# A convolution, attention and expert kernel: index gathers woven with the scatters, part of the index comparison moved into the routing loop, two loops reordered

## What was changed

In the convolution stage the group statistics stand ahead of the second transpose on VectorE, the products of the means and variances stand one round later, and the squares of the deviations are taken by ScalarE in place of three steps of VectorE; the variance product adds the squares and the channel variances in PSUM. In the routing loop TensorE takes the next image's gate products ahead of the first down product and the table's transposes behind the next turns; ScalarE takes its SiLU ahead of the normalised tile, and the table last. The comparison of 112 of the 128 tiles stands in the last pass but one, the rest in the last pass; `le`, `xgT`, `gate_s` and `actT` have memory of their own. GpSimd's gathers of table rows and of token rows are interleaved, in groups of four, and 12 of the 32 stand between the scatters, of which 8 belong to this stage. The last group of slots is worked out behind the fourth expert, and TensorE waits for the down weights only at its first down product. A constant of the last stage is renamed throughout, which is not shown.

```diff
@@ -293,16 +292,26 @@
+            def squares(b):
+                act.wait_ge(neg_ok, b + 1)
+                if later(b):
+                    act.wait_ge(gvar, b)
+                for h in range(HALVES):
+                    act.activation(g_sq[:, h:h + 1], g_mv[:, h, 0:1], ACT.Square, bias=g_neg[:, h:h + 1]).then_inc(sq_ok, 1)
+
             def body(b, k, s):
...
                         tokens(b - 2, k - 1, s, r)
+                    if r == 1 and exists(b, 1):
+                        squares(b + 1)
                     if r < 2 and exists(b, -3):
...
+            squares(0)
             normalise(0, 0, 0)
@@ -316,23 +325,19 @@
                 dve.wait_ge(x_in[s][h], 16 * k + 16)
+                if later(b):
+                    dve.wait_ge(gvar, b)
                 for c in range(2):
...
-            def deviations(b):
+            def negated(b):
                 dve.wait_ge(gmean, b + 1)
...
                     dve.wait_ge(shift_ok, b)
-                dve.tensor_scalar(g_neg[:, :], ps_g[:, 0:HALVES], -1.0, None, ALU.mult).then_inc(dev_ok, 1)
-                dve.wait_ge(dev_ok, 3 * b + 1)
-                dve.tensor_tensor(g_dev[:, :], g_mv[:, :, 0], g_neg[:, :], ALU.add).then_inc(dev_ok, 1)
-                dve.wait_ge(dev_ok, 3 * b + 2)
-                dve.tensor_tensor(g_dev[:, :], g_dev[:, :], g_dev[:, :], ALU.mult).then_inc(dev_ok, 1)
-                dve.wait_ge(dev_ok, 3 * b + 3)
-                dve.tensor_tensor(g_sq[:, :], g_dev[:, :], g_mv[:, :, 1], ALU.add).then_inc(sq_ok, 1)
+                dve.tensor_scalar(g_neg[:, :], ps_g[:, 0:HALVES], -1.0, None, ALU.mult).then_inc(neg_ok, 1)
@@ -365,15 +370,15 @@
             def body(b, k, s):
-                if exists(b, -1):
-                    turn(b - 1, 1 - s, 1)
                 if exists(b, 1):
...
                 if exists(b, -1):
+                    turn(b - 1, 1 - s, 1)
+                if exists(b, -1):
                     turn(b - 1, 1 - s, 2)
                 if exists(b, 1):
-                    deviations(b + 1)
+                    negated(b + 1)
                 if exists(b, -2):
@@ -390,7 +395,7 @@
                 statistics(0, 0, 0, h)
-            deviations(0)
+            negated(0)
             variance(0)
@@ -403,8 +408,9 @@
             def group_variances(b):
-                pe.wait_ge(sq_ok, b + 1)
-                pe.matmul(ps_g[:, HALVES:2 * HALVES], gavg[:, :], g_sq[:, :], start=True, stop=True).then_inc(gvar, 1)
+                pe.wait_ge(sq_ok, 2 * b + 2)
+                pe.matmul(ps_g[:, HALVES:2 * HALVES], gavg[:, :], g_sq[:, :], start=True, stop=False)
+                pe.matmul(ps_g[:, HALVES:2 * HALVES], gavg[:, :], g_mv[:, :, 1], start=False, stop=True).then_inc(gvar, 1)
@@ -444,9 +450,9 @@
                         tokens(b - 2, s, r // 2)
-                    if r == 1 and exists(b, 1):
+                    if r == 2 and exists(b, 1):
                         group_means(b + 1)
-                    if r == 5 and exists(b, 1):
+                    if r == 6 and exists(b, 1):
                         group_variances(b + 1)
@@ -1822,7 +1828,9 @@
-        le = xT[:, 0].rearrange("p k t -> p (k t)")
+        le = sb("le", [P, ALL_TILES * EXPERTS])
+        tile_early = sb("tile_early", [P, EXPERTS])
+        tile_late = sb("tile_late", [P, EXPERTS])
         tile_of = sb("tile_of", [P, EXPERTS])
@@ -1835,10 +1843,9 @@
         xg = xn[:, :, :, :].rearrange("p s i f -> p (s i) f")
-        free = xT[:, 1].rearrange("p k t -> p (k t)")
-        xgT = free[:, 0:4 * P].rearrange("p (s k t) -> p s k t", s=2, k=HALVES)
-        gate_s = free[:, 4 * P:6 * P].rearrange("p (s t) -> p s t", s=2)
-        actT = free[:, 6 * P:8 * P].rearrange("p (s t) -> p s t", s=2)
+        xgT = sb("xgT", [P, 2, HALVES, P])
+        gate_s = sb("gate_s", [P, 2, P])
+        actT = sb("actT", [P, 2, P])
         zero = sb("zero", [P, C])
@@ -2049,26 +2057,43 @@
             pool.wait_ge(xn_ok, TILES * B)
-            for e in range(EXPERTS):
+
+            def find(e):
                 pool.indirect_dma_start(found[:, e].rearrange("p a t -> p (a t)"), None, route_tab[:, :],
...
+            def gather(e):
+                if e % PER_GROUP == 0:
+                    pool.wait_ge(read_ok, e // PER_GROUP + 1)
+                pool.indirect_dma_start(xg[:, e, :], None, xn2_rows[:, :],
+                                        bass.IndirectOffsetOnAxis(read_u[:, e:e + 1], 0)).then_inc(xg_in[e // PER_GROUP], 16)
+
+            def scatter(e):
+                if e % PER_GROUP == 0:
+                    pool.wait_ge(write_ok, e // PER_GROUP + 1)
+                pool.wait_ge(y_ok, e + 1)
+                er.scatter(pool, t2_rows, e)
+
+            def four(what, g):
+                for e in range(PER_GROUP * g, PER_GROUP * (g + 1)):
+                    what(e)
+
+            four(find, 0)
+            four(find, 1)
             for s in range(2):
...
             pool.wait_ge(turned, 4 * B)
-            for g in range(BATCHES_OF):
-                pool.wait_ge(read_ok, g + 1)
-                for e in range(PER_GROUP * g, PER_GROUP * (g + 1)):
-                    pool.indirect_dma_start(xg[:, e, :], None, xn2_rows[:, :],
-                                            bass.IndirectOffsetOnAxis(read_u[:, e:e + 1], 0)).then_inc(xg_in[g], 16)
-
-            pool.wait_ge(write_ok, BATCHES_OF)
-            pool.wait_ge(zero_out, 16)
+            four(gather, 0)
+            four(find, 2)
+            four(gather, 1)
             pool.wait_ge(half_out, 16 * B)
+            between = ([(find, e) for e in range(3 * PER_GROUP, 4 * PER_GROUP)]
+                       + [(gather, e) for e in range(2 * PER_GROUP, 4 * PER_GROUP)])
             for e in range(SCATTERS_FIRST):
-                pool.wait_ge(y_ok, e + 1)
-                er.scatter(pool, t2_rows, e)
+                scatter(e)
+                for what, other in between[2 * e:2 * e + 2]:
+                    what(other)
@@ -2133,21 +2158,21 @@
                 for g in range(SHARED_CHUNKS):
+                    half_gate(b, g)
                     if plus(b, 3):
                         normal_tiles(1 - s, 2 * g, 2 * g + 1)
-                    half_gate(b, g)
+                    half_act_high(b, g)
                     if plus(b, 3):
                         normal_tiles(1 - s, 2 * g + 1, 2 * g + 2)
-                    half_act_high(b, g)
                 if plus(b, 2):
...
                     half_high(b + 1, 1 - s)
-                table(b)
                 if plus(b, 2):
...
                     columns(b + 2, s, 3)
+                table(b)
@@ -2313,15 +2338,47 @@
                 half_act_low(b, 3)
+                if isinstance(b, int) and b == B - 1:
+                    first_rows()
                 if plus(b, 4):
...
                 half_rows(b, 0)
+                if isinstance(b, int) and b == B - 2:
+                    early_rows()
                 if plus(b, 4):
...
                 half_rows(b, 1)
+
+            EARLY = (B - 2) * TILES
+
+            def early_rows():
+                dve.wait_ge(kept_ok, 3 * (B - 2))
+                dve.tensor_scalar(le[:, 0:EARLY * EXPERTS], cum[:, 0:EARLY, :].rearrange("p i e -> p (i e)"), slot[:, :], None,
+                                  ALU.is_le).then_inc(early_ok, 1)
+                dve.wait_ge(early_ok, 1)
+                dve.tensor_reduce(tile_early[:, :], le[:, 0:EARLY * EXPERTS].rearrange("p (i e) -> p e i", e=EXPERTS), AX.X,
+                                  ALU.add).then_inc(early_ok, 1)
+
+            def first_rows():
+                dve.wait_ge(kept_ok, 3 * B)
+                dve.tensor_scalar(le[:, EARLY * EXPERTS:], cum[:, EARLY:, :].rearrange("p i e -> p (i e)"), slot[:, :], None,
+                                  ALU.is_le).then_inc(step, 1)
+                dve.tensor_scalar(slot_1[:, :], slot[:, :], 1.0, None, ALU.add).then_inc(step, 1)
+                dve.wait_ge(step, 2)
+                dve.tensor_reduce(tile_late[:, :], le[:, EARLY * EXPERTS:].rearrange("p (i e) -> p e i", e=EXPERTS), AX.X,
+                                  ALU.add).then_inc(early_ok, 1)
+                dve.wait_ge(early_ok, 3)
+                dve.tensor_tensor(tile_of[:, :], tile_early[:, :], tile_late[:, :], ALU.add).then_inc(step, 1)
+                dve.wait_ge(step, 3)
+                dve.tensor_scalar(tile_in[:, :], tile_of[:, :], float(ALL_TILES - 1), None, ALU.min).then_inc(step, 1)
+                dve.wait_ge(step, 4)
+                dve.scalar_tensor_tensor(out=row_f[:, :], in0=tile_in[:, :], scalar=float(EXPERTS), in1=expert[:, :],
+                                         op0=ALU.mult, op1=ALU.add).then_inc(step, 1)
+                dve.wait_ge(step, 5)
+                dve.tensor_copy(row_u[:, :], row_f[:, :]).then_inc(row_ok, 1)
@@ -2342,23 +2399,8 @@
-            dve.wait_ge(kept_ok, 3 * B)
-            dve.tensor_scalar(le[:, :], cum[:, :, :].rearrange("p i e -> p (i e)"), slot[:, :], None, ALU.is_le
```

(68 more changed lines are left out.)

## What the kernel has to compute

```python
x = x + conv3x3_grouped(group_norm(x, 32 groups))      # group norm: mean and variance of 8 channels x 1024
t = to_tokens(x)                                       # 16384 tokens x 256
t = t + attention(layer_norm(t))
h = layer_norm(t).reshape(-1, 256)
# t = t + ffn(h):
shared = silu(h @ gate_w) * (h @ up_w) @ down_w * sigmoid(h @ shared_gate_w)
probs = softmax(h @ gate_w_experts)                    # 16 experts
w, idx = top_k(probs, 8);  w = w / sum(w)
pos = running count of earlier tokens that chose the same expert
slot = minimum(pos, 128)                               # an expert takes its first 128 tokens
for each expert e, over the 128 tokens it took:
    y[token] += (silu(h @ Wg_e) * (h @ Wu_e)) @ Wd_e * w
out = y + shared
```

## Baseline

| what | value |
|---|---|
| time, median of 3 runs | 3622.78 us (3617.69 to 3663.96) |
| the profiled execution: its own time | 3629.39 us |
| the profiled execution: span | 3626.6 us |
| mean granted TensorE clock | 0.894 |
| PE (matmul) busy | 3048.7 us, 84% |
| DVE (VectorE) busy | 2187.3 us, 60% |
| ACT (ScalarE) busy | 1666.7 us, 46% |
| POOL (GpSimd) busy | 677.4 us, 19% |

### One profiled run, no edit

The page is one execution under the profiler, slowest core; times in us unless marked ns, Lnnn a source line. Parts: engine busy times, 40 slices in busy tenths (PEclk is TensorE's granted clock), DMA queues, the critical chain, the costliest instruction groups (busy, mean ns, idle before and its releaser), DMA issues. The chain is left out here.

```text
span 3626.6 us, 67506 instructions
## 1 busy us (share of the span) xinstructions
PE 3048.7 (84%) x20976; PEld 2420.6 (67%) x20976; DVE 2187.3 (60%) x7653; ACT 1666.7 (46%) x3029; POOL 677.4 (19%) x632
## 2 busy tenths in 40 slices
PE   7896789888888898888888988988856999955999
PEld 3333567677676776766776767767735787754888
DVE  4665576766766667667767667676635655542443
ACT  2444454535445455455455454453524555412343
POOL 4665020202202102012022022020121000032000
PEclk9888899988898899898999889998967999978999
DMA  4766442432323423323333234233206333133443
GB/s 140 226 202 188 108 126 70 104 87 84 94 83 80 111 77 97 92 87 95 95 90 89 76 86 112 71 84 95 78 7 212 119 126 121 65 93 81 160 138 105
DMA packets 277097, 385.63 MB, mean 106 GB/s; under 512 B 42704, under 2 KB 213856, under 8 KB 272736
## 3 DMA queue, kind: packets, MB, share of 16 engines
q1 hardware_dynamic: 266336, 358.76, 34.3%
q0 software_dynamic: 10496, 24.13, 2.8%
HBM read 149.75 MB, written 96.67 MB: 68 GB/s over the span
## 5 line engine op out<-in xcount | busy, mean ns | idle before, releaser
L1247 DVE CUSTOM_DVE_ANT_0 a_gain<-a_ps_sc,a_gain 128x256 f32<-128x256 f32 x2048 | 770.8, 421 | 340.7 <-ACT a_gain L1037 213.5
L1537 PE MATMUL a_ps_sc<-a_k_st,a_q_st 128*128 128x256 f32 x4096 | 823.2, 335 | 136.2 <-DVE a_mx L1247 110.7
L1037 ACT ACTIVATE a_gain<-a_ps_sc 128x512 f32<-128x512 f32 x1024 | 596.0, 599 | 508.1 <-PE a_ps_sc L1537 411.6
L1537 PEld LDWEIGHTS a_ps_sc<-a_k_st,a_q_st 128*128 128x128 f32 x4096 | 633.2, 214 | 280.6 <-DVE a_mx L1247 182.2
L907 POOL DMA_INDIRECT a_xr<-xn_tok,a_pick_row x80 | 77.7, 972 | 1686.6 <-DVE a_pick_row L1290 1602.2
L420 PE MATMUL f_ps_conv<-f_pad,f_w_all 32*32 32x512 f32 x4608 | 235.6, 699 | 11.7 <-DMA f_bias_t<-conv_b 9.8
L1604 PEld LDWEIGHTS a_ps_w<-a_probT,a_v_tok 128*128 128x128 f32 x1536 | 210.9, 221 | 16.2 <-issue 15.5
L1604 PE MATMUL a_ps_w<-a_probT,a_v_tok 128*128 128x128 f32 (+1 forms) x1536 | 217.1, 305 | 0.5 <-ACT a_probT L1068 0.5
L1582 PE MATMUL a_ps_w<-a_kT,a_q_bd 128*128 128x512 f32 (+1 forms) x384 | 188.8, 622 | 10.3 <-DVE a_q_bd L1300 7.1
L925 POOL TENSOR_SCALAR a_hot<-a_iota,a_pick_f 128x256 fp32r<-128x256 f32 (+1 forms) x160 | 180.7, 1144 | 1.4
L1247 DVE DVE_READ_ACCUMULATOR2_ANT a_mx<- 128x1 f32 x2048 | 169.1, 83 | 0.0
(11 more groups left out here) (274 smaller groups left out, 6748.7 us busy)
## 6 DMA issues: line engine op xcount, KB each, us to landing
a_q_st<-a_q_hi SPq DMA_DIRECT2D x256, 128.0 KB, 2.3
a_q_st<-a_q_lo SPq DMA_DIRECT2D x256, 128.0 KB, 2.3
f_xin<-x SPq DMA_DIRECT2D x32, 512.0 KB, 8.3
f_xres<-x SPq DMA_DIRECT2D x64, 256.0 KB, 4.7
t_tok<-f_t_sb SPq DMA_DIRECT2D x16, 1024.0 KB, 7.7
xn_tok<-f_xn_sb SPq DMA_DIRECT2D x16, 1024.0 KB, 4.5
a_xn<-xn_tok SPq DMA_DIRECT2D x16, 1024.0 KB, 5.5
a_k_st<-a_ks_hi SPq DMA_DIRECT2D x512, 32.0 KB, 2.0
```

The lines of the kernel that those rows point to most:

```text
L1037: act.activation(gain[:, u % 2].rearrange("p a s -> p (a s)"), ps_sc[:, u % 2, 1, :], ACT.Relu).then_inc(s_gain, 1)
L1247: ins = dve.tensor_tensor_reduce(gain[:, u % 2, j, :], ps_sc[:, u % 2, 0, HALF * j:HALF * j + HALF], gain[:, u % 2, j, :], 1.0, NEG, ALU.a ...
L1537: ins = pe.matmul(ps_sc[:, u % 2, part, HALF * j:HALF * j + HALF], q_st[:, s, P * i:P * i + P], k_st[:, s, j, HALF * part:HALF * part + HA ...
```

## On the chip

Faster: a run takes 2.7% less time than it did.

| what | before | after |
|---|---|---|
| time, median | 3630.55 us (4 runs, 3617.69 to 3663.96) | 3539.45 us (4 runs, 3517.89 to 3548.28) |
| the profiled execution: span | 3626.6 us | 3535.5 us |
| mean granted TensorE clock | 0.894 | 0.900 |
| PE (matmul) busy | 3048.7 us, 84% | 3034.9 us, 86% |
| DVE (VectorE) busy | 2187.3 us | 2138.2 us |

The ratio after to before is 0.9725, 95% interval 0.9668 to 0.9782: faster by over 2%. All ratios here are of the faster executions of each kernel, since some executions of any kernel run at a lower clock and take longer, while medians are of all executions, and one profiled execution, that of experiment 5, was of the slow kind.

The account below looks back on a forecast made before the run. TensorE was taken to bound the convolution stage and routing loop, GpSimd's queue the index phase. Gains of 25 + 22 + 18 = 65 us from 3622.8 gave 3558 us, with a range of 3532 to 3594 us.

Parts of the forecast that it names:

- The convolution stage: TensorE sets the pace; earlier statistics and later means remove nearly all of 37.5 us in 15 waits; 25 us counted.
- The squares on ScalarE: Convolution, slower side: they delay tokens and normalisation, TensorE waits some 4 us per image; with stretched scatters about 3650 us.
- the scale would arrive in time: Convolution: variance product a round later, but the scale also waits for the last transpose and residual; no loss.
- The routing loop: TensorE bound; next image's gate products, some 3.6 us, fill 16 waits (26.3 us) for the low half; 22 us counted.
- The index phase: GpSimd's queue sets the time; early comparison and interleaved gathers shorten the chain the shared stage waits for; 18 us counted.
- The first gather and first scatter: Index phase: first gather near 3199 us, not 3210.56; first scatter near 3224, not 3251.17, behind 20 gathers, not 32.
- eight scatters left for the next stage in place of ten: After the index phase: eight scatters follow, not ten, at some 4.6 us each; 9 us more gain.
- The end of the stage: Index phase: last experts wait for gathers woven between scatters, so the end comes near 3268 us, about 8.5 us earlier.

Follow-up runs that it names:

- experiment 5: The whole change, but with all 32 gathers again ahead of the first scatter and the comparison kept in the loop; ratio to the kernel before 0.9696 (0.9632 to 0.9760).

## Afterwards

### Why the prediction was wrong

The main cause of the outcome is the convolution stage: it ends 60.4 us earlier (332.4 to 272.0 us), two thirds of the 91.1 us. TensorE no longer stops for 2 us per image to wait for the group statistics (28.7 us in 14 waits), and it no longer runs at the lower clock behind these stops (a mean of 0.86 before, 1.00 after), which is the other half of the gain.

- **The outcome.** The prediction was a gain of 65 us to 3558 us, with a chance of 0.58 for a change within 2%. Measured were a gain of 91.1 us, 3539.45 us and a ratio of 0.9725 (0.9668 to 0.9782), which is faster by over 2%. The time lay inside the range of 3532 to 3594, but the outcome held likelier did not come.
- **The convolution stage, the step that failed.** It was rightly named as bound by TensorE, with 14 waits of 2.0 us to be had, and 25 us were counted; 60.4 came. The waits went, all of them. The lower clock behind a wait was put at nothing. Before, the clock between 60 and 260 us was 0.86, and behind one pause TensorE worked for some 7 us at 1.2 GHz; with the pauses gone it was 1.00. With the pauses of the old stage only filled, by three products whose result nothing reads, the clock was 1.00 too, and the stage ended 17.9 us earlier in spite of 14 us of added work. So the term of 25 us should have been near 29 for the waits and 32 for the clock. The Trainium skill, page "TensorE: Matmul & The Clock Gate", section "Part 1: The HAM clock gate", states that the clock has two levels and is set by how busy the engine has recently been. The convolution stage agrees, with 0.50 behind a pause (though not behind each) and 1.00 without them; the routing loop, below, does not.
- **The squares on ScalarE.** They were thought of only as a danger that holds up tokens and normalisation. The runs showed the opposite: with the order changed and VectorE's three steps kept, TensorE waited 16.8 us for the padded image and the stage ended at 292.3 us, not 272.0. The prediction's claim that the scale would arrive in time though the variance product stands a round later was right only with the squares on ScalarE.
- **The routing loop.** It was held to be bound by TensorE, which waited for the low half of the last product's input ahead of its down products; the next image's gate products were to fill that time. That was right: of 16 such waits (26.3 us) one is left. 22 us were counted, the stretch up to the last down product gave 15.4, and the loop's 15 passes 17.9. With the loop's old order put back alone the passes took 409.3 us and not 390.1. Here the clock worked the other way. With TensorE busy for 99.4% of the time it was granted 0.90, and 0.93 to 0.94 with the waits in place, so part of the gain was taken back. Why a fuller engine was granted less stays open.
- **The index phase.** GpSimd's chain of gathers and scatters was held to set the end, which it does: in all eight traces the span ends 300.8 to 303.4 us behind the start of the last scatter. 18 us were counted, 26.0 came. The first gather and first scatter were forecast well: 27 us earlier for the first scatter, 25.6 measured against the last down product. So was the gain of having eight scatters left for the next stage in place of ten: 9 us were forecast, and they took 32.7 us from first to last start and not 41.1. Mis-sized was what lies between. The end of the stage was put 8.5 us earlier, as the last experts would wait for their gathers; GpSimd's first scatter of the next stage went out 15.9 us earlier (62.6 in place of 78.5 us behind the last down product). Two gathers between scatters cost nothing there: eight scatters started 4.7 us apart, the same as six bare ones before (3251.17 to 3274.78 us). With the gathers all ahead of the scatters again, and the comparison still in the loop, 15.7 of the 26.0 us were lost in the one trace there is, up to 4.5 of them by a wait that this edit makes; so 10.3 to 14.8 us are the early comparison's.
- **Attention** has the same code in all these kernels, and took 10.5 us more in the trace after than before. No cause in the change was found for it: over eight traces the same code took 2194 to 2241 us, so these 10.5 us are within what an execution varies.

The terms as measured, 60.4 + 15.4 + 26.0 - 10.7 (attention and the stretch ahead of it), make the 91.1 us of the two spans. That the time fell inside the range was in part luck: the 35 us missing for the convolution stage and 8 for the index phase stood against 7 too many for the loop, 11 lost in attention, and a kernel before that was put at 3622.8 us where four executions have a median of 3630.55.

### What to carry to other kernels

A short wait that TensorE meets regularly in a dense stage can cost twice its length (here 28.7 us of waits cost 60.4 us), so look at the granted clock of the stage beside the wait before pricing its removal; where a stage gets full, part of the gain can go back to the clock, as it did in the routing loop. Find the producer's place in its engine's order first (here statistics ahead of a transpose), and follow the chain behind it to the next wait: with the variance product a round later, the padded image was in time only once the chain was made shorter by another engine. Where a chain of transfers that wait for one another leaves its queue idle, independent gathers can be issued into the gaps; here two between each pair of scatters cost nothing, at 4.7 us from scatter to scatter with and without them.

### What the runs showed of the hardware

VectorE's additions and products of two elements per partition, both inputs in SBUF, ended only with the GpSimd instruction beside them. All executions of the last step before, and all of ScalarE's squares after (count, then shortest, median and longest in ns):

```profile
L335 DVE TENSOR_TENSOR f_g_sq<-f_g_dev,f_g_mv x16: 160/2290/2300, 10.0 to 299.6; 128x2 f32<-128x2 f32 x16
```

```profile
L300 ACT ACTIVATE f_g_sq<-f_g_mv,f_g_neg x32: 279/284/295, 9.6 to 240.9; 128x1 f32<-128x1 f32 x32
```

And one such pair in the timeline of before:

```profile
161.07 1.27 POOL L234 TENSOR_TENSOR f_tT<-f_tT,f_xres 128x512 f32<-128x512 f32 x1 [2.49 <-DVE f_tT L348]
161.18 1.17 DVE L333 TENSOR_TENSOR f_g_dev<-f_g_dev 128x2 f32<-128x2 f32 x1
...
162.29 2.37 POOL L228 TENSOR_TENSOR f_xres<-f_xres,f_bias_t 128x1024 f32<-128x1024 f32 x1
162.39 2.29 DVE L335 TENSOR_TENSOR f_g_sq<-f_g_dev,f_g_mv 128x2 f32<-128x2 f32 x1
```

Each VectorE step ends with the GpSimd one that had started 0.1 us before it; the shortest execution of the last step takes 0.16 us. The Trainium skill, page "SBUF — State Buffer", section "SBUF: two separate sides", states that a VectorE operation with two SBUF inputs and a GpSimd one that reads SBUF exclude each other on a shared pair of ports, which the one that starts first holds for its whole instruction. The trace agrees, with 2.29 us in place of 0.16. ScalarE's squares took 0.28 us each beside the same GpSimd work.

TensorE's granted clock can fall after a stop of only 2.1 us, and not after each one. Before, two such stops lie 18 us apart, at 177.2 to 179.2 and 195.1 to 197.2 us. Behind the first the clock stayed at 1.00 up to the second; behind the second it fell to 0.50. What decides this was not found out. The end of the first stop and what follows it, then the same of the second (start and end, length, busy time and count of PE, PEld, DVE, ACT and POOL, granted clock, DMA share, GB/s):

```profile
178.00:180.00 2.00, 0.79 (x17) 0.50 (x26) 1.01 (x3) 0.79 (x2) 1.88 (x1) 1.00 1.09 380
180.00:182.00 2.00, 2.00 (x52) 0.75 (x33) 1.21 (x4) 0.74 (x2) 0.40 (x1) 1.00 0.82 334
182.00:184.00 2.00, 2.00 (x45) 0.81 (x29) 1.97 (x2) 1.82 (x4) 2.00 (x2) 1.00 0.01 2
...
196.00:198.00 2.00, 0.79 (x17) 0.50 (x26) 1.01 (x3) 0.55 (x2) 1.98 (x1) 1.00 1.09 365
198.00:200.00 2.00, 2.00 (x40) 0.68 (x28) 1.21 (x4) 0.57 (x2) 0.40 (x1) 0.73 0.95 386
200.00:202.00 2.00, 2.00 (x41) 0.67 (x24) 1.97 (x2) 1.99 (x5) 2.00 (x2) 0.50 0.06 25
```
